# Whole-bank copies and SBUF DMA for the pair dots of a DLRM tower, with nine one-hot tables instead of seven

## The diff under test

Two tables of 1,250 rows (features 2 and 3) move from the gather to the one-hot way: nine one-hot tables, 17 gathered features. For tiles 0 to 2 the slots of `combined_t` are packed (27 instead of 32 for each of the four batch rows), so a product is 108 x 104; each PSUM bank is copied whole, 108x416, into `staged`, one bank by ScalarE and one by VectorE, and 16 DMAs inside SBUF for each tile carry the diagonal blocks from `staged` to `pairs`. `staged` is single: the copies of a tile wait for the DMAs of the tile before. Tile 3 keeps the padded layout and the 26x56 copies. In the plan the dots of tile 1 come before layer 1 of tile 0, and those of tile 2 before layer 1 of tile 1. The weights of layer 1 are loaded later, behind the split of the last two tables (the last two chunks behind the split of earlier chunks, whose places they take), and split beside the dots of tiles 0 and 1.

```diff
-ONE_HOT = [1, 7, 12, 17, 18, 22, 23]
+ONE_HOT = [1, 7, 12, 17, 18, 22, 23, 2, 3]
...
-GROUPS = [(0, 4), (4, 8), (8, 12), (12, 16), (16, 18), (18, N_GATHERED)]
+GROUPS = [(0, 4), (4, 8), (8, 12), (12, 14), (14, 16), (16, N_GATHERED)]
...
+ROWS_OUT, COLS_OUT = QUADS * SLOTS, QUADS * COLS
...
-W_PLACES = [4, 5, 6, 2, 3, 0, 1]
+W_PLACES = [3, 4, 0, 1, 2, 3, 4]
...
     def dots(t, beside):
-
         for m in range(SPANS):
             steps.append(("dots", t, m))
             for step in beside[m]:
                 take(1) if step == "take" else steps.append(step)
-        steps.append(("split", t))
+
+    def layer1(t, beside):
+        for n in range(len(L1_PARTS)):
+            steps.append(("layer1", t, n))
+            take(beside[n])
 
     for i in range(N_HOT):
         steps.append(("hot", i))
-
         if i == 3:
             steps.append(("x_slot", 0))
-        if i >= N_HOT - 2:
-            n = (i - N_HOT + 2) * W_EARLY // 2
-            steps.extend(("weights_hi", c) for c in range(n, n + W_EARLY // 2))
         steps.append(("hot_slot", i))
         take(1 if i >= 1 else 0)
+    steps.append(("pads", 0))
+    dots(0, [weights(0), weights(1), weights(2), weights(3)])
+    take(2)
+    dots(1, [weights(4), weights(5), weights(6), []])
+    steps.append(("split", 0))
+    layer1(0, [0, 1, 0, 1])
+    steps.extend([("turn", 0), ("split", 1)])
     take(1)
-    steps.append(("pads", 0))
-    steps.extend(("weights_lo", c) for c in range(W_EARLY))
-    dots(0, [weights(4), ["take"] + weights(5), weights(6), []])
+    steps.append(("layer2", 0))
+    take(2)
+    dots(2, [[], [], [], []])
+    layer1(1, [0, 0, 0, 1])
+    steps.append(("turn", 1))
     take(1)
-    steps.extend([("layer1", 0, 0), ("layer1", 0, 1)])
+    steps.extend([("layer2", 1), ("split", 2)])
     take(1)
-    steps.extend([("layer1", 0, 2), ("layer1", 0, 3)])
-    dots(1, [[("turn", 0)], [], ["take"], []])
-    steps.append(("layer2", 0))
-    take(1)
-    steps.extend([("layer1", 1, 0), ("layer1", 1, 1)])
-    take(1)
-    steps.append(("layer1", 1, 2))
-    take(2)
-    steps.append(("layer1", 1, 3))
-    dots(2, [[("turn", 1)], [], ["take"], []])
-    steps.append(("layer2", 1))
-    take(1)
-    steps.extend([("layer1", 2, 0), ("layer1", 2, 1)])
-    take(1)
-    steps.append(("layer1", 2, 2))
-    take(1)
-    steps.append(("layer1", 2, 3))
-    take(2)
+    layer1(2, [0, 0, 0, 0])
     steps.append(("turn", 2))
+    take(len(transposes))
     dots(3, [[]] * SPANS)
+    steps.append(("split", 3))
     return steps + [("layer2", 2), ("last_layer1", 0), ("last_layer1", 1), ("last_turn", 0), ("last_bias", 0),
...
+        staged = sb("staged", [ROWS_OUT, COLS_OUT, QUAD])
         gathered = sb("gathered", [P, GATHER_RING, N_GATHERED, D])
-        combined_t = sb("combined_t", [P, TILES, QUAD, QUADS, QUAD])
+
+        combined_t = sb("combined_t", [P, TILES - 1, QUAD, QUADS, SLOTS])
+        last_combined_t = sb("last_combined_t", [P, QUAD, QUADS, QUAD])
         x_t = sb("x_t", [P, B])
...
-        def hot_slot(i):
-
-            return combined_t[:, :, :, :, i]
-
-        def by_batch(ap):
-
-            return ap.rearrange("p (t j k) -> p t k j", t=TILES, j=QUADS)
+        def fill_slot(act, i, src):
+
+            ahead = (TILES - 1) * P
+            act.activation(combined_t[:, :, :, :, i],
+                           src[:, 0:ahead].rearrange("p (t j k) -> p t k j", t=TILES - 1, j=QUADS), ACT.Copy)
+            return act.activation(last_combined_t[:, :, :, i],
+                                  src[:, ahead:B].rearrange("p (j k) -> p k j", j=QUADS), ACT.Copy)
 
...
+        def stage_dots(copy, t, m, b):
+
+            src = dot_spans[(t * SPANS + m) % 2][0:ROWS_OUT, b * BANK:b * BANK + BANK_GROUPS * COLS_OUT].rearrange(
+                "p (k n) -> p n k", k=BANK_GROUPS)
+            k = m * SPAN_ROWS + b * BANK_GROUPS
+            return copy(staged[:, :, k:k + BANK_GROUPS], src)
+
+        def pairs_of(t, lo, hi):
+            return pairs[:, t, :, lo:hi, :].rearrange("p j c k -> p c j k")
+
+        def split_of(split, t, lo, hi):
+            return split[:, t % 2, lo:hi, :].rearrange("p c (j k) -> p c j k", j=QUADS)
...
-            load_weights([0, 1, 2])
+            sp.wait_ge(table_lo_done, tables_split(N_HOT - 1))
+            load_weights([0, 1])
+            sp.wait_ge(table_lo_done, tables_split(N_HOT))
+            load_weights([2, 3, 4])
             for q in range(QUADS):
                 sp.dma_start(pairs[(q + 1) * QUAD - SPARE:(q + 1) * QUAD], x_rows[q]).then_inc(x_rows_in, 16)
-            sp.wait_ge(table_lo_done, tables_split(N_HOT - 1))
-            load_weights([3, 4])
-            sp.wait_ge(table_lo_done, tables_split(N_HOT))
-            load_weights([5, 6])
+            for c in (5, 6):
+                sp.wait_ge(w1_lo_done, W_PLACES[:c].index(W_PLACES[c]) + 1)
+                load_weights([c])
...
+            for t in range(TILES - 1):
+                sp.wait_ge(moved_dve, SPANS * (t + 1))
+                sp.wait_ge(moved_act, SPANS * (t + 1))
+                for j in range(QUADS):
+                    for q in range(QUADS):
+                        at = j * COLS + first_col(q)
+                        sp.dma_start(pairs[q * QUAD:q * QUAD + COLS, t, j],
+                                     staged[j * SLOTS:j * SLOTS + COLS, at:at + QCOLS, :]).then_inc(pairs_in, 16)
...
                     act.wait_ge(dot_span_full, i * SPANS + m + 1)
+                    if i < TILES - 1:
+                        if m == 0 and i >= 1:
+                            act.wait_ge(pairs_in, SHUFFLE * i)
+                        stage_dots(lambda d, a: act.activation(d, a, ACT.Copy), i, m, 0).then_inc(moved_act, 1)
+                        continue
                     move_dots(lambda d, a: act.activation(d, a, ACT.Copy), i, m, (2, 3)).then_inc(moved_act, 1)
...
-                    act.wait_ge(moved_act, SPANS * (i + 1))
-                    act.wait_ge(moved_dve, SPANS * (i + 1))
+                    if i < TILES - 1:
+                        act.wait_ge(pairs_in, SHUFFLE * (i + 1))
+                    else:
+                        act.wait_ge(moved_act, SPANS * (i + 1))
+                        act.wait_ge(moved_dve, SPANS * (i + 1))
                     if i == 0:
                         act.wait_ge(x_rows_in, 16 * QUADS)
                     if i >= 2:
                         act.wait_ge(h1_full, i - 1)
                     for lo, hi in PAIR_PARTS:
-                        act.activation(pairs_hi[:, i % 2, lo:hi, :], pairs[:, i, lo:hi, :],
+                        act.activation(split_of(pairs_hi, i, lo, hi), pairs_of(i, lo, hi),
                                        ACT.Copy).then_inc(pairs_hi_done, 1)
...
                     dve.wait_ge(dot_span_full, i * SPANS + m + 1)
+                    if i < TILES - 1:
+                        if m == 0 and i >= 1:
+                            dve.wait_ge(pairs_in, SHUFFLE * i)
+                        stage_dots(dve.tensor_copy, i, m, 1).then_inc(moved_dve, 1)
+                        continue
                     move_dots(dve.tensor_copy, i, m, (0, 1)).then_inc(moved_dve, 1)
...
+                        if i < TILES - 1:
+                            last = pe.matmul(dot_spans[n % 2][0:ROWS_OUT, at:at + COLS_OUT],
+                                             combined_t[:, i, k].rearrange("p j s -> p (j s)"),
+                                             combined_t[:, i, k, :, 1:SLOTS],
+                                             start=True, stop=True)
+                            continue
                         last = pe.matmul(dot_spans[n % 2][:, at:at + QUADS * COLS],
-                                         combined_t[:, i, k].rearrange("p j s -> p (j s)"),
-                                         combined_t[:, i, k, :, 1:SLOTS],
+                                         last_combined_t[:, k].rearrange("p j s -> p (j s)"),
+                                         last_combined_t[:, k, :, 1:SLOTS],
                                          start=True, stop=True)
                     last.then_inc(dot_span_full, 1)
```

More of the change, by code:

```diff
@@ L56 @@
 WARM_UP = 25
+ROWS_OUT, COLS_OUT = QUADS * SLOTS, QUADS * COLS
 PAIR_PARTS = [(0, 1), (1, 3), (3, QCOLS)]
 PARTS = len(PAIR_PARTS)
+SHUFFLE = 16 * QUADS * QUADS
 SPARE = 6
@@ L62 @@
 X_ROWS = SPARE - 1
-W_PLACES = [4, 5, 6, 2, 3, 0, 1]
+W_PLACES = [3, 4, 0, 1, 2, 3, 4]
 L1_PARTS = [(0, 1), (1, 3), (3, 5), (5, QCOLS)]
-W_EARLY = 4
 def first_col(q):
@@ L170, in dlrm_kernel @@
         n_raw = TABLE_RING * MAX_CHUNKS * D
-        arrivals = sb("arrivals", [P, max(n_raw, QCOLS * H1)])
+        arrivals = sb("arrivals", [P, n_raw])
         table_raw = arrivals[0:ROW_PARTS, 0:n_raw].rearrange("p (r n) -> p r n", r=TABLE_RING)
-        w1_raw = arrivals[:, 0:QCOLS * H1].rearrange("p (c n) -> p c n", c=QCOLS)
+        w1_raw = arrivals[:].rearrange("p (c n) -> p c n", n=H1)
         hot_ids_b = sb("hot_ids_b", [ROW_PARTS, IDB_RING, B], i16)
```

(34 more changed lines are left out.)

## The computation

```python
# ids: (512, 26); 26 tables of 1,000, 1,250, 12,500 or 125,000 rows x 128, float32
e = jnp.stack([tbl_f[ids[:, f]] for f in range(26)], axis=1)          # (512, 26, 128)
combined = jnp.concatenate([e, r_dense_x[:, None, :]], axis=1)        # (512, 27, 128)
interact = jnp.einsum('bfd,bgd->bfg', combined, combined)             # (512, 27, 27)
z = interact[:, TRIU_I, TRIU_J]                                       # 351 pairs
h = jnp.concatenate([z, r_dense_x], axis=1)                           # (512, 479)
h = jnp.maximum(h @ W_top1 + b_top1, 0.0)                             # 479 -> 512
h = jnp.maximum(h @ W_top2 + b_top2, 0.0)                             # 512 -> 256
return h @ W_top3                                                     # 256 -> 1
```

## Where the time went without the edit

| | before |
|---|---|
| median of 3 runs | 130.95 us (130.82 to 132.6) |
| the profiled execution, its own time | 131.49 us |
| its span in the profile | 129.7 us |
| PE busy | 107.3 us (83%) |
| DVE busy | 73.5 us (57%) |
| ACT busy | 75.4 us (58%) |
| POOL busy | 80.9 us (62%) |
| HBM read | 12.74 MB |

### Profiler output for the unedited kernel

One profiled execution on the slowest core, in us unless ns is written; L12 is line 12 of the kernel. 1 busy time (PEld: TensorE's weight loads), 2 busy tenths in 40 slices (PEclk: granted clock), 3 DMA queues, 4 the chain that ended last, 5 costly groups with the idle time before them and its releaser, 6 DMA issues.

```text
span 129.7 us, 1943 instructions
## 1 busy us (share of the span) xinstructions
PE 107.3 (83%) x626; PEld 90.5 (70%) x626; DVE 73.5 (57%) x223; ACT 75.4 (58%) x208; POOL 80.9 (62%) x83
## 2 busy tenths in 40 slices
PE   4929989988936975965499999989999569998992
PEld 4827766866815755964378997869997347996970
DVE  5384999797619512589800797503987002888222
ACT  4253579799356807799712599435896132887110
POOL 3877878788778877778777877778777750000000
PEclk9986999999995589999779999999999999999999
DMA  3999767677998963211121212212122120000000
GB/s 56 202 263 234 212 148 198 160 163 187 337 139 168 272 213 93 71 46 51 51 61 40 61 47 54 58 48 61 40 63 54 49 66 0 0 0 0 5 0 1
DMA packets 6598, 12.87 MB, mean 99 GB/s; under 512 B 1802, under 2 KB 3449, under 8 KB 6564
## 3 DMA queue, kind: packets, MB, share of 16 engines
q1 hardware_dynamic: 4156, 7.76, 23.4%
q0 software_dynamic: 2432, 4.99, 16.4%
HBM read 12.74 MB, written 0.00 MB: 98 GB/s over the span
## 4 chain that ended last, share of the span: by engine, by line
POOL 60%; issue 18%; PE 12%; DMA 3%; DVE 3%; POOLq 1%; ACT 1%
POOL gathered L353 60%; PE dot_span L612 5%; DVE pairs L287 2%; DMA gathered<-tbl,idx 2%; DMA idx<-ids 1%; PE ht_bank L670 1%; POOLq L157 1%; PE h_bank L552 1%; PE h_bank L556 1%; PE slot_bank L556 1%; PE slot_bank L552 1%; PE slot_bank L553 1%; PE h_bank L553 1%; ACT pairs L422 0%; PE ht_bank L665 0%
## 5 line engine op out<-in xcount | busy, mean ns | idle before, releaser
L353 POOL DMA_INDIRECT gathered<-tbl,idx x76 | 80.1, 1055 | 24.2 <-issue 22.9
L287 DVE COPY pairs<-dot_span 26x56 f32<-26x56 f32 x128 | 26.5, 207 | 20.1 <-PE dot_span L612 18.4
L612 PE MATMUL dot_span<-combined_t 128*128 128x104 f32 x256 | 30.7, 275 | 2.3 <-DVE pairs L287 1.2
L612 PEld LDWEIGHTS dot_span<-combined_t 128*128 128x128 f32 x256 | 29.6, 192 | 3.4 <-DVE pairs L287 1.5
L422 ACT ACTIVATE pairs<-dot_span 26x56 f32<-26x56 f32 x128 | 26.8, 209 | 8.5 <-PE dot_span L612 7.0
L478 DVE TENSOR_SCALAR one_hot<-hot_ids_b,row_numbers 125x512 fp32r<-125x512 int16 x49 | 20.3, 485 | 2.2 <-DMA hot_ids_b<-hot_ids 2.2
L415 ACT ACTIVATE combined_t<-slot_bank 128x512 f32<-128x512 f32 (+2 forms) x24 | 12.3, 530 | 11.1 <-PE slot_bank L591 10.7
L576 PE MATMUL h_bank<-one_hot,table_hi 125*128 125x512 f32 x32 | 15.4, 483 | 3.3 <-DVE table_lo L462 2.6
L591 PE MATMUL slot_bank<-ident,gathered 128*128 128x128 f32 x76 | 12.2, 280 | 4.3 <-DMA gathered<-tbl,idx 3.8
L552 PE MATMUL h_bank<-w_hi,pairs_hi 128*128 128x512 f32 (+1 forms) x28 | 11.7, 416 | 4.4 <-ACT pairs_hi L432 4.4
L591 PEld LDWEIGHTS slot_bank<-ident,gathered 128*128 128x128 f32 x76 | 9.5, 145 | 7.4 <-issue 5.2
(11 more groups left out here) (57 smaller groups left out, 105.8 us busy)
## 6 DMA issues: line engine op xcount, KB each, us to landing
arrivals<-tbl SPq DMA_DIRECT2D x7, 448.0 KB
arrivals<-w_pairs SPq DMA_DIRECT2D x7, 256.0 KB, 11.7
gathered<-tbl,idx POOLq DMA_INDIRECT x76, 2.9
hot_ids_b<-hot_ids SPq DMA_DIRECT2D x7, 125.0 KB
w_sb<-w SPq DMA_DIRECT2D x1, 512.0 KB, 12.4
arrivals<-tbl SPq DMA_DIRECT2D x7, 52.0 KB
pairs<-x_rows SPq DMA_DIRECT2D x4, 84.0 KB
x_t<-dense_t SPq DMA_DIRECT2D x1, 256.0 KB, 7.7
```

The source lines that it names most:

```text
L287: last = copy(dst, src)
L353: pool.indirect_dma_start(gathered[:, t % GATHER_RING, n, :], None, tables[GATHERED[n]], bass.IndirectOffsetOnAxis(ap=idx[:, at:at + 1], a ...
L612: last = pe.matmul(dot_spans[n % 2][:, at:at + QUADS * COLS], combined_t[:, i, k].rearrange("p j s -> p (j s)"), combined_t[:, i, k, :, 1: ...
```

## Measured

Slower: a run takes 22.2% more time than it did.

The changed kernel takes 160.55 us (160.0 to 161.23, 4 runs) against 131.03 us: ratio 1.222, 95% interval 1.211 to 1.233. It is 29.5 us slower. The forecast was 127 us. Executions of one kernel lie up to 3% apart here, the longer ones mostly at a lower mean granted clock, so the range stands behind each median.

A forecast was written before the change was run, and what follows sets the result against it. TensorE's fixed order was to bind the kernel once the gathers stopped binding: 57 us to the dots, 47.7 to tile 3's dots and 21.3 to the end make 126 us of span, 127 us of time, range 122.5 to 132.5.

The forecast's parts named there:

- the shuffles, with `staged` single, may cost 1 us back: Between the first dots and tile 3's: the DMAs from the single staging tile may add 1 us.
- The strongest way to the other side: Tables at 8 us each, TensorE waiting for `staged` in each tile: 134 us; chance of over 2% slower 0.16.
- The gathers' row ends near 94 us, so it stops binding.: GpSimd's row of gathers, eight fewer, ends near 94 us instead of 104.97 and no longer sets the time.
- Two tables take 12 us, the dots start near 57 us.: Ahead of the dots: two added one-hot tables at 6 us each; dots start near 57 us instead of 50.65.
- the waits taken out: Before the dots: most of the 3.22 us wait for the last one-hot goes, and 2 to 3 us of half clock.
- From the first dots to tile 3's, 10 us less.: Stretch from first dots to tile 3's: shorter waits, fewer transposes and narrower dots cut 57.7 us to 47.7 us.

The follow-up runs named there:

- the run with added loads: Changed kernel with 4 added loads putting weights into the pair tiles early, as in the runs with fewer, smaller or no shuffle DMAs (142.65, 163.52, 133.87 us).

## Looking back

### Why the prediction was wrong

The change was forecast at 127 us, a gain of 4 us, and took 160.55 us, 29.5 us more than before.

**The main cause.** The blocks of a tile go from the staging tile to the pair tiles in 16 DMAs on one queue (the shuffle), and SyncE's queue takes 0.74 us for each issue, one behind the other: 11.9 us until the last one starts and 2.08 us until it lands, 14 us a tile. With those DMAs left out, and everything else of the change kept, the kernel took 133.87 us (131.82 to 136.1): the shuffle is 26.7 of the 29.5 us. It is the number of issues: with a seventh of the bytes in as many DMAs the issue stayed at 743 ns and the kernel took 163.52 us; with a quarter of the DMAs, each of full size, it took 142.65 us (one run each).

**The step that failed: "the shuffles, with `staged` single, may cost 1 us back".** The term was 1 us and measured 26.7 us. Nothing was worked out for it; nowhere is the time of an issue multiplied by the sixteen of a tile. Of the 33.5 us between forecast and result this term is 25.7 us. The trace of before had prices of an issue to hand, in SyncE's timeline:

```profile
9.37 0.75 SPq L307 DMA_DIRECT2D arrivals<-tbl  x2
...
18.29 0.76 SPq L307 DMA_DIRECT2D arrivals<-tbl  x2
...
28.58 2.17 SPq L318 DMA_DIRECT2D arrivals<-w_pairs  x3
```

Two loads of one table take 0.76 us of its queue, 0.38 us each, and three loads of weights 2.17 us, 0.72 us each on average. Sixteen issues are thus 6 to 12 us, and with the landing more than the 6.3 us of a tile's dots, which should have ended the idea of a shuffle that costs 1 us; the true issue is 0.74 us.

**How 14 us a tile become 27 us.** The shuffle comes into TensorE's path in three places. Tile 1's copies wait for the single staging tile, and TensorE waits 10.95 us for them. ScalarE, in its fixed order, waits 7.79 us for the second shuffle at the split of tile 1, while a bank of transposes stands full, and TensorE waits 6.33 us for that bank. Before layer 1 of tile 2 it waits 5.50 us for the split. Those are 22.8 us. ScalarE's row for the second of them:

```profile
101.48 1.13 ACT L455 ACTIVATE pairs_hi<-pairs 128x128 fp32r<-128x128 f32 x3 [7.79 <-DMA pairs<-staged]
```

Behind each of the three the granted clock is lower, 0.65, 0.70 and 0.52: 32 products of the dots take 5.10 us where 32 took 3.29 us, and the 64 of tile 2 take 8.25 us where the 64 of tile 0 took 6.29 us, 3.8 us together; layer 1 of tile 2 takes 7.3 us where that of tile 1 took 4.9 us. That makes 29 us. The kernel with the DMAs left out has 1.2 us of a longer wait for a gather and 1.65 us of slow dots behind it instead, and the difference, 26.1 us, is what the two kernels differ by from the first dots to tile 3's (79.8 less 53.7).

The Trainium skill's page "TensorE: Matmul & The Clock Gate", in its part "HAM oscillation — how this bites in real kernels", describes such a clock that falls when TensorE idles; the trace agrees, with 0.12 us of TensorE work from 70 to 80 us and a clock of 0.65 from 80 to 87 us.

**"The strongest way to the other side" named this wait and priced it wrong.** It said that the 16 DMAs of a tile might be so long that TensorE waits for `staged`, that the tables might cost 8 us each, and gave 134 us for both. The wait came, for `staged` at tile 1 and for the splits behind it. The tables cost 5.9 us each and not 8. What failed is the price of the wait: the DMAs cost 26.7 us, where the whole rival stood 7 us over the forecast, and so the range ended at 132.5 us.

**"The gathers' row ends near 94 us, so it stops binding."** It stopped binding at the end: the kernel with the DMAs left out has no wait for a gather in front of tile 3, and in the changed kernel GpSimd is out of the chain. The row itself ended later than forecast, its last gather starting at 98.8 us, since a gather came every 1.43 us and not every 1.34. But the time did not follow, because TensorE's own order was as long as GpSimd's row.

**"Two tables take 12 us, the dots start near 57 us."** Right: the dots start at 58.2 us. With the small copies put back, nine tables let the dots start at 56.9 us and seven at 45.2 us, 11.7 us apart. The 45.2 us are 5.5 us earlier than before with as many tables, as the forecast had it for the waits taken out. In the time of those two kernels the tables were worth 6.3 us by the medians and 4.5 us by the fastest executions.

**"From the first dots to tile 3's, 10 us less."** Also too much, and the second step that failed. Without its 1 us for the shuffle the forecast for this stretch is 46.7 us; with the shuffle left out it was 53.7 us, in the longest of five executions. TensorE is busy in 46.6 us of them, so the forecast had in effect taken away all idle time. Before, TensorE was busy in 49.6 of the 57.7 us, and 8.2 us were idle; now 7.1 us are. The order did not remove the waits; some moved, such as 1.98 us for a gather that tile 1's dots now want earlier. The work did shrink: 64 products of 108 rows take 6.29 us at full clock instead of 7.6 us, 1.3 us a tile or 3.9 us in three, where the forecast said 2.5. Of the 33.5 us between forecast and result, this stretch and the somewhat later start of the dots are the 7.9 us that the shuffle does not explain. In the profiled execution the dots start 8.5 us later than before and the stretch is 4 us shorter; the measured time is 1.8% over before, about 2 us, and the rest lies within the spread of the executions.

**What was not asked at all: whether the parts of the change need each other.** The weights of layer 1 are split beside the dots of tiles 0 and 1. With whole-bank copies that fits; with the small copies ScalarE has 2.4 us of work for every 16 products, against 1.9 us of TensorE, and the kernel with the new order, seven tables and small copies took 139.09 us. So the order does not pay without a cheap way out of PSUM, and the cheap way out of PSUM here ends in 16 issues. That the order pays with one is not shown: no kernel had it with whole-bank copies and seven tables.

**What stays open.** A second staging tile was not tried. It would take away the wait of 10.95 us for the copies, but not the one for the split behind them, since the first split cannot start before the first shuffle lands at 80.3 us. TensorE would have finished tile 1's dots near 73 us, by the times of the trace, so my estimate is that some 8 us of the wait would stay. Fewer and larger DMAs with the same pairs were not tried either. Why an issue from `staged` costs 743 ns and one of a load from HBM into the same partitions 310 to 460 ns was not found; its size in bytes is ruled out.

### What to carry to other kernels

Count the DMA issues of a stage and multiply by the duration of one on that queue before weighing bytes: 16 issues of 23 KB took 12 us, and a second queue won 3 us of 29.5 (157.44 us, one run) while its engine had other work. When copies are moved off two engines into DMAs, compare the whole row, from last copy to last landing, with the time of the tile behind which it is to hide (14 us against 6 us here). And when a change moves work from GpSimd's row to TensorE, ask how much idle time TensorE's own order has left and which waits will really go: it was 8 us behind the first dots here, and 7 of them stayed.

### What the runs showed of the hardware

A DMA issue on SyncE's queue from one SBUF tile to another took 743 ns whether its 26 rows were 128 or 896 B long. In the run with added loads, the issue of a load of 26 rows from HBM into the same partitions took 330 and 460 ns, as two of its four lines show:

```profile
51.84 0.33 SPq L332 DMA_DIRECT2D pairs<-w_pairs  x1
...
54.20 0.46 SPq L332 DMA_DIRECT2D pairs<-w_pairs  x1
```

SyncE's and ScalarE's queues issue such DMAs at the same time, at 743 and 785 ns; SyncE's took 743 ns alone too, ScalarE's was not measured alone. ScalarE's arithmetic stands still while its queue issues: 7.37 us in one piece.
